# Written-out instruction orders for the prologue, the first, the second and the last three groups of a fused transformer layer

**Profile.** How to read it: one execution, slowest core, us unless ns; L and a number is a source line. 1 busy time by engine, 2 the same in 40 slices (tenths; PEclk the granted TensorE clock), 3 DMA queues, 4 the chain that set the end, 5 groups by cost and what they waited for, 6 DMA issues and landing times.

```text
span 1487.9 us, 43300 instructions
## 1 busy us (share of the span) xinstructions
PE 1339.9 (90%) x14340; PEld 1144.8 (77%) x14340; DVE 1195.3 (80%) x2479; ACT 1154.3 (78%) x2620; POOL 1055.5 (71%) x1274
## 2 busy tenths in 40 slices
PE   2688979999999999999999999999999999997523
PEld 1576858888888888888888888888888888886312
DVE  3666678989898888989898988889898989886434
ACT  2676758888888888888888888888988888885222
POOL 2565658787879697887878796968878787867130
PEclk9899989999999999999999999999999999999666
DMA  6364653646556564646565565646464655546121
GB/s 160 79 145 100 112 124 83 122 106 131 121 109 130 105 145 95 130 113 120 113 132 119 108 131 109 141 90 138 111 121 107 131 120 112 122 82 105 22 50 29
DMA packets 480961, 164.47 MB, mean 111 GB/s; under 512 B 427024, under 2 KB 478352, under 8 KB 480912
## 3 DMA queue, kind: packets, MB, share of 16 engines
q1 hardware_dynamic: 480912, 163.83, 52.6%
HBM read 50.51 MB, written 4.19 MB: 37 GB/s over the span
## 4 chain that ended last, share of the span: by engine, by line
PE 78%; DVE 6%; DMA 5%; ACT 3%; POOL 3%; issue 2%; SPq 2%; POOLq 0%; DVEq 0%; ACTq 0%
PE bank L1031 53%; PE bank L1068 7%; PE bank L1106 5%; PE bank L1168 3%; PE bank L1145 3%; PE bank L1181 2%; PE bank L1175 2%; DMA pT<-prob 2%; PE bank L1156 1%; PE bank L1134 1%; ACT E L734 1%; SPq L519 1%; DMA nT<-nb 1%; DMA turnedX<-halves 1%; POOL c_lo L595 1%
## 5 line engine op out<-in xcount | busy, mean ns | idle before, releaser
L615 POOL TENSOR_TENSOR prob<-E,prob 128x512 f16<-128x512 f32 x256 | 310.8, 1219 | 89.8 <-ACT prob L703 88.5
L1031 PE MATMUL bank<-pT,c_hi 128*128 128x256 f16 x2048 | 353.2, 275 | 21.9 <-DVE W L893 7.9
L601 POOL TENSOR_SCALAR E<-E,rden 128x256 f32<-128x256 f32 x512 | 254.5, 514 | 147.1 <-DVE rden L841 146.4
L1031 PE MATMUL bank<-c_hi,qp_hi 128*128 128x256 f16 x1024 | 281.3, 275 | 14.2 <-DVE qp_lo L820 6.2
L1031 PE MATMUL bank<-pT,c_lo 128*128 128x256 f16 x1024 | 281.7, 275 | 0.0
L1031 PE MATMUL bank<-c_hi,qp_lo 128*128 128x256 f16 x1024 | 281.0, 274 | 0.0
L1031 PE MATMUL bank<-c_lo,qp_hi 128*128 128x256 f16 x1024 | 280.9, 274 | 0.0
L734 ACT ACTIVATE E<-bank,nmax 128x256 f32<-128x256 f32 x512 | 235.8, 473 | 23.8 <-DVE nmax L836 23.1
L1031 PEld LDWEIGHTS bank<-pT,c_hi 128*128 128x128 f16 x2048 | 196.1, 99 | 55.8 <-issue 11.3
L820 DVE TENSOR_TENSOR o_lo<-bank,o_hi 128x512 f16<-128x512 f32 x256 | 172.6, 684 | 58.8 <-ACT o_hi L706 57.9
L703 ACT ACTIVATE prob<-E 128x512 f16<-128x512 f32 x256 | 160.8, 634 | 54.8 <-DMA pT<-prob 30.2
(11 more groups left out here) (148 smaller groups left out, 3384.9 us busy)
## 6 DMA issues: line engine op xcount, KB each, us to landing
cst<-in_ctx_n SPq DMA_DIRECT2D x64, 256.0 KB, 3.0
cst<-in_ctx_t SPq DMA_DIRECT2D x64, 256.0 KB, 3.3
xin<-in_x SPq DMA_DIRECT2D x16, 256.0 KB, 2.8
x<-in_x SPq DMA_DIRECT2D x16, 256.0 KB, 2.7
pT<-prob SPq DMA_TRANSPOSE x256, 3.1
kd<-k SPq DMA_DIRECT2D x128, 32.0 KB, 2.0
out_dram<-yo SPq DMA_DIRECT2D x16, 256.0 KB, 4.6
sT<-in_wq SPq DMA_DIRECT2D x4, 256.0 KB, 7.3
```

The costliest lines, as they stand in the source:

```text
L601: last = pool.tensor_scalar(E[:, slot, :, j, :], E[:, slot, :, j, :], rden[:, slot, j:j + 1], 1.0, ALU.mult, ALU.mult)
L615: pool.tensor_tensor(flat(prob[:, e[1] % NP, 1]), flat(E[:, e[1] % NE]), flat(prob[:, e[1] % NP, 0]), ALU.subtract).then_inc(p_low, 1)
L1031: last = pe.matmul(o, a, b, start=(k == 0), stop=(k == n - 1))
```

**Timings so far.**

| | us |
|---|---|
| median of 3 runs (1490.01 to 1491.14) | 1491.01 |
| the profiled execution's own time | 1489.69 |
| its span in the trace | 1487.9 |
| PE busy (share of the span) | 1339.9 (90%) |
| DVE busy | 1195.3 (80%) |
| ACT busy | 1154.3 (78%) |
| POOL busy | 1055.5 (71%) |

**Computes.**

```python
x = x + xattn(layernorm(x), ctx)     # q = x1@Wq, kv = ctx@Wkv, 16 heads of 64,
                                     # softmax(q k^T / 8) v, then @Wo + bo
x = x + attn(layernorm(x))           # 16 heads of 16, scores * d^-0.5 * |i-j|/64,
                                     # softmax, @v, layernorm(gamma, beta)
x = x + ffn(layernorm(x))
# ffn: h = bit_linear(x, w1); depthwise conv of width 3 along the sequence; silu;
#      bit_linear(h, w2)
# bit_linear: x rounded to 8 bits by its row's largest value, w to -1, 0, 1 by mean |w|,
#             then x @ w.T
# x: (64, 64, 256) f32; ctx: (64, 256, 256) f32; w1: (1024, 256); w2: (256, 1024)
```

**Patch.** PROLOGUE is ordered anew: the layernorm's X1a stands ahead of PAD and the weight pieces, and the splits of WQ 0 to 2, WK 0 to 3 and context blocks 0 and 1 stand ahead of q 0. Iteration 0 uses the new list FIRST, iteration 1 SECOND, iteration 15 a list of its own, and the lists of iterations 16 and 17 are rewritten. The weight events that used to be inserted behind DT and F events are members of FIRST and SECOND. Banks of iterations 0 and 15 go round in the order of use. ORDER, the loop's banks and every event's own instructions stay. The diff, with parts of the new lists left out:

```diff
 
 LAST = {
+    NG - 1: [
+        ("PV", -1), ("F1",), ("q", 2), ("qp", 1, 1), ("CX", 3), ("qp", 1, 2), ("LN", "F"), ("S", 1), ("qp", 1, 3),
+        ("out", 3), ("S", 2), ("S", 3), ("EX", 1), ("RC", 1), ("F1a",), ("EX", 2), ("F1b",), ("PH", 0), ("PL", 0),
...
+        ("PL", 5), ("qp", 3, 0), ("RC", 7), ("F3", 3), ("nD", "A"), ("EX", 9), ("PH", 6), ("PL", 6), ("DT", 5),
...
+        ("PH", 15), ("PL", 15), ("DT", 15), ("F6",), ("APV", 1), ("A7",), ("LN", "O"), ("out", 2), ("A7a",),
+        ("PV", 12), ("PV", 13), ("PV", 14), ("A7b",),
+    ],
     NG: [
-        ("PV", -1), ("F1",), ("LN", "F"), ("out", 3), ("F1a",), ("F1b",), ("RB",), ("y", 0), ("y", 1), ("A1",), ("LN", "A"), ("nH", "F"), ("nL", "F"), ("nD", "F"), ("F3", 0),
-        ("A1a",), ("nH", "A"), ("nL", "A"), ("nD", "A"), ("F3", 1), ("Aq",), ("Ak",), ("XB",), ("F3b", 0), ("F3b", 1), ("F3", 2), ("F3", 3),
-        ("F3b", 2), ("Av",), ("F3b", 3), ("AS", 0, 0), ("AS", 0, 1), ("AX", 0), ("F4", 0, 0), ("F4", 0, 1),
-        ("F4", 1, 0), ("F4", 1, 1), ("AH", 0), ("AL", 0), ("AD", 0), ("AS", 1, 0), ("F4b", 0), ("F4c", 0), ("F4b", 1),
-        ("AS", 1, 1), ("APV", 0), ("F5", 0), ("F4c", 1), ("AX", 1), ("F5", 1), ("AH", 1), ("AL", 1), ("AD", 1), ("F6",),
+        ("F1",), ("PV", -1), ("LN", "F"), ("out", 3), ("F1a",), ("F1b",), ("RB",), ("y", 0), ("nH", "F"),
+        ("nL", "F"), ("y", 1), ("A1",), ("LN", "A"), ("A1a",), ("nD", "F"), ("nH", "A"), ("nL", "A"), ("F3", 0),
+        ("F3", 1), ("F3b", 0), ("nD", "A"), ("Aq",), ("Ak",), ("F3b", 1), ("F3", 2), ("F3", 3), ("F3b", 2),
+        ("F3b", 3), ("Av",), ("AS", 0, 0), ("AS", 0, 1), ("F4", 0, 0), ("F4", 0, 1), ("F4", 1, 0), ("F4", 1, 1),
+        ("AX", 0), ("AH", 0), ("AL", 0), ("F4b", 0), ("AD", 0), ("F4c", 0), ("F4b", 1), ("AS", 1, 0), ("AS", 1, 1),
+        ("AX", 1), ("AH", 1), ("F5", 0), ("F4c", 1), ("F5", 1), ("AL", 1), ("APV", 0), ("AD", 1), ("F6",), ("XB",),
         ("APV", 1), ("A7",), ("LN", "O"), ("A7a",), ("A7b",),
     ],
     NG + 1: [
-        ("F1",), ("LN", "F"), ("F1a",), ("F1b",), ("nH", "F"), ("nL", "F"), ("nD", "F"), ("F3", 0), ("F3", 1), ("F3b", 0), ("F3b", 1), ("F3", 2), ("F3", 3),
-        ("F3b", 2), ("F3b", 3), ("F4", 0, 0), ("F4", 0, 1), ("F4", 1, 0), ("F4", 1, 1), ("F4b", 0), ("F4c", 0),
-        ("F4b", 1), ("F5", 0), ("F4c", 1), ("F5", 1), ("F6",),
+        ("F1",), ("LN", "F"), ("F1a",), ("F1b",), ("nH", "F"), ("nL", "F"), ("nD", "F"), ("F3", 0), ("F3", 1),
+        ("F3b", 0), ("F3b", 1), ("F3", 2), ("F3", 3), ("F3b", 2), ("F3b", 3), ("F4", 0, 0), ("F4", 0, 1),
+        ("F4", 1, 0), ("F4b", 0), ("F4c", 0), ("F4", 1, 1), ("F5", 0), ("F4b", 1), ("F4c", 1), ("F5", 1), ("F6",),
     ],
 }
 
 
-WEIGHTS = {
-    (0, 0): [("WQ", 3), ("LW", 0)],
-    (0, 2): [("W", 0), ("LW", 1)], (0, 6): [("W", 1), ("LW", 2)], (0, 10): [("W", 2), ("LW", 3)],
-    (1, 0): [("W", 3)],
-}
-
-QUANTIZE = {
-    ("F4", 1, 1): [("WS", 3), ("WT", 3), ("WU", 3), ("LW", 4), ("W", 4)],
-    ("F6",): [("WS", 4), ("WT", 4), ("WU", 4)],
-}
-
-PROLOGUE = [("X1",), ("LN", "X"), ("PAD",), ("WQ", 0), ("WK", 0), ("X1a",), ("nH", "X"), ("nL", "X"), ("nD", "X"), ("q", 0), ("C0", 0), ("WQ", 1), ("qp", 0, 0), ("qp", 0, 1),
-            ("q", 1), ("qp", 0, 2), ("qp", 0, 3), ("WK", 1), ("WQ", 2), ("S", 0), ("C0", 1), ("EX", 0), ("RC", 0),
-            ("C0", 2), ("qp", 1, 0), ("WK", 2), ("WK", 3), ("C0", 3)]
+PROLOGUE = [
+    ("X1",), ("LN", "X"), ("X1a",), ("PAD",), ("WQ", 0), ("nH", "X"), ("WK", 0), ("WK", 1), ("nL", "X"), ("C0", 0),
+    ("nD", "X"), ("C0", 1), ("WQ", 1), ("WK", 2), ("WK", 3), ("WQ", 2), ("q", 0), ("q", 1), ("qp", 0, 0),
+    ("qp", 0, 1), ("qp", 0, 2), ("qp", 0, 3), ("qp", 1, 0), ("C0", 2), ("C0", 3), ("S", 0), ("EX", 0), ("RC", 0),
+]
+
+FIRST = [
+    ("S", 1), ("qp", 1, 1), ("qp", 1, 2), ("EX", 1), ("RC", 1), ("S", 2), ("WQ", 3), ("PH", 0), ("X0",), ("X1",),
+    ("PL", 0), ("EX", 2), ("RC", 2), ("qp", 1, 3), ("LN", "X"), ("S", 3), ("DT", 0), ("PH", 1), ("PL", 1),
+    ("q", 2), ("q", 3), ("EX", 3), ("S", 4), ("S", 5), ("X1a",), ("PH", 2), ("PL", 2), ("qp", 2, 0), ("DT", 1),
+    ("PV", 0), ("EX", 4), ("LW", 0), ("DT", 2), ("nH", "X"), ("EX", 5), ("LX", 0), ("RC", 3), ("PH", 3), ("S", 6),
...
+    ("LX", 3), ("W", 2), ("LW", 3), ("PV", 14), ("EX", 16), ("CX", 2), ("RC", 16),
+]
+
+SECOND = [
+    ("qp", 1, 1), ("qp", 1, 2), ("S", 1), ("qp", 1, 3), ("PV", -1), ("CX", 3), ("q", 2), ("S", 2), ("PH", 0),
+    ("EX", 1), ("PL", 0), ("DT", 0), ("out", 3), ("EX", 2), ("RC", 1), ("S", 3), ("PH", 1), ("RC", 2), ("S", 4),
+    ("EX", 3), ("EX", 4), ("S", 5), ("W", 3), ("PL", 1), ("RB",), ("PH", 2), ("PL", 2), ("DT", 1), ("DT", 2),
...
+    ("qp", 4, 1), ("out", 1), ("APV", 0), ("PV", 12), ("CX", 0), ("PH", 15), ("AD", 1), ("PL", 15), ("DT", 14),
+    ("DT", 15), ("qp", 4, 2), ("qp", 4, 3), ("PV", 13), ("CX", 1), ("LX", 2), ("LX", 3), ("WS", 4), ("WT", 4),
+    ("WU", 4), ("APV", 1), ("A7",), ("LN", "O"), ("S", 16), ("qp", 5, 0), ("EX", 16), ("RC", 16), ("A7a",),
+    ("PV", 14), ("A7b",), ("out", 2), ("CX", 2),
+]
 
 STEP = ("S", "EX", "RC", "PH", "PL", "DT", "PV")
 
@@ -154,18 +213,11 @@
 
 
 def events(i):
-    out = []
-    for e in ORDER:
-        if present(e, i):
-            out.append(e)
-            if e[0] == "DT":
-                out += WEIGHTS.get((i, e[1]), [])
-        elif i == 1:
-            out += QUANTIZE.get(e, [])
-    return out
-
-
-LISTS = {-1: PROLOGUE} | {i: events(i) for i in (0, 1, 2, NG - 1)} | LAST
+
+    return [e for e in ORDER if present(e, i)]
+
+
+LISTS = {-1: PROLOGUE, 0: FIRST, 1: SECOND, 2: events(2)} | LAST
 FIRST_LOOP, END_LOOP = 2, NG - 1
 FULL = [e for e in LISTS[2] if e[0] in BANKED]
 
@@ -176,8 +228,8 @@
     BANK_OF[_e] = _n % 8 if _n < _eights else (_n - _eights) % 7
 BANK_OF[("WS", 3)] = BANK_OF[("F4", 1, 1)]
 BANK_OF[("WS", 4)] = BANK_OF[("F6",)]
-BANKS = {i: BANK_OF for i in (0, 1, 2, NG - 1)}
-for _i in (-1, NG, NG + 1):
+BANKS = {i: BANK_OF for i in (1, 2)}
+for _i in (-1, 0, NG - 1, NG, NG + 1):
     BANKS[_i] = {e: n % NBANK for n, e in enumerate(e for e in LISTS[_i] if e[0] in BANKED)}
 
 
```

**Outcome.** The kernel now needs 3.4% less time.

The changed kernel takes 1439.78 us (median of 4 runs, 1434.52 to 1442.56), beside 1490.51 us for the kernel before (4 runs, 1489.68 to 1491.14). The ratio is 0.9656, 95% interval 0.9627 to 0.9684: faster by 3.4%, 50.7 us. That lies 1.2 us under the range that was given, and the gain is 1.75 times the 29 us forecast.

A forecast was written before the change was run, and what follows sets the result against it. The TensorE was taken to bound the middle, chains of waits between engines the head and tail. Terms 9 + 10 + 5 + 5 = 29 us, 1491 - 29 = 1462 us; range 1441 to 1479, 8 times in 10.

The forecast's parts named there:

- The middle: Iterations 2 to 14, ruled by ORDER: bound by the TensorE and unchanged, so no gain was forecast there.
- Prologue: Before the first scores: weight and context splits move into the 12 us wait for the transposed rows; 9 us.
- Iterations 0 and 1: Spreading weight splits and quantisation that the TensorE waits behind recovers about a third of its idle time; 10 us.
- three stretches: Sampled stretches for iterations 0 and 1: TensorE idle 13.0, 5.0 and 10.7 us, at clocks of 0.81, 0.95 and 0.82.
- Tail: Iterations 15 and 16 and the last feed-forward chain: two terms of 5 us each.
- The 5 for iteration 16: Iteration 16: the new list normalises earlier, ahead of the transpose of the self attention's rows; 5 us.
- The other 5: The end of iteration 15 and the last feed-forward chain together give 5 us more.
- The rival: Handwritten orders add a cross-engine wait in iterations 0, 1 and 15, some 5 us each: about 1497 us; slower, chance 0.04.

**Why the prediction was too small.**

The direction held, the size did not: 29 us were forecast, 50.7 measured, and 1439.8 us lies just below the range of 1441 to 1479. The main cause of the outcome is that in iterations 0 and 1, the two behind the prologue, the weight events (loads of weights, the passes that split or quantise them) stood where they stopped the chain from scores to probabilities to products, and the new lists place them apart. With them put back into the changed kernel it took 1464.5 us, 24.7 us of the 50.7; spread in the kernel before, with nothing else altered, they gave 16.9 us. The new prologue alone gave 12.6 us. What lies between the kernel with the prologue alone (1478.6 us) and the one with the weight events put back (1464.5 us) is the new order of the steps, the banks and the lists of the tail, 14.1 us together.

- The middle, forecast as unchanged. Right: from the first to the last output store of the loop it took 978.0 us before and 978.1 after.
- Prologue, forecast 9 us. Nearly right. The first projection does start where it did (24.4 and 24.8 us), and the splits moved under the wait for the first transpose. From there to the first scores I expected about 9 us in place of 14.6; it took 10.5, and the first score reduction came 5.8 us earlier. With the new prologue alone it came 5.2 us earlier and iteration 0 was 5.8 us shorter, where two splits (5.18 us) no longer lay between its first and second score reductions. That makes 11.0 us by stages, 12.6 us by the times.
- Iterations 0 and 1, forecast 10 us: "about a third" of the idle time of three stretches. This is the step that failed: the term was mis-sized. The two iterations gave 37.1 us, about 5.8 of it the prologue's. The stretches held 28.7 us of TensorE idle time, the two iterations 34.6 us; three quarters of that went, 26.1 us, not a third, for which I had no reason. And idle time was not all: the clock of 0.91 and 0.93 rose to 0.97 and 0.96, and the same matmuls took about 10 us less. I quoted the low clocks and put no price on them. The largest hole cost twice, once as the hole, once as slow matmuls behind it: from 190 to 200 us the TensorE was busy for 3.3 us only, and the granted clock of the next 10 us was 0.59, so most of them ran at the lower of the two levels, 1.2 GHz and not 2.4.
- Why so much of it could go. Three waits made 18.2 of the 34.6 us (7.9, 5.9 and 4.4), and in the changed kernel the longest are two of 2.6 us. Part of the cause was in the queue of the SyncE, which issues loads and transposes in one order: four weight loads, each waiting for its buffer, held it for 26.1 us in all; in the changed kernel weight loads hold it 0.2 us. With only the loads moved behind the next transposes, and the pass that reads the last load moved with it, iteration 1 fell from 97.3 to 91.3 us and the kernel by 9.2; with all weight events spread but the steps left as they were, iteration 1 fell to 89.2 and the kernel by 16.9. With that pass alone moved iteration 1 fell to 95.2 only. So the 26.1 us in the queue were worth some 9 us of the kernel's time. The Trainium skill, DMA: Bandwidth & Descriptors, section "Anatomy of one DMA — SWDGE (gpsimd) path", says that DMA engines do not wait on semaphores, and that a semaphore wait happens on the issuing sequencer before dispatch. The trace agrees for SyncE's queue: the load waited 8.8 us there, and the transpose behind it, whose probabilities had been ready for 9 us, was issued 0.6 us after it.
- What the prediction named was half of this. It said that splits and quantisation stand in front of work that the TensorE waits for. In iteration 0 that is so: with the loads out of the way it fell by 2.6 us, with the passes spread too by 7.7. In iteration 1 a load that waited for such passes, and held up transposes that did not need them, cost more than the rest (load and the pass that reads it 6.0 of 8.1 us); the prediction has no such load.
- Order of the steps. I gave it no term. With the weight events in their old places the new steps, with the new banks, took 4.2 us less in iteration 0 and 4.4 less in iteration 1 than the old steps with the same prologue. Adding up: prologue 11.0, weight events spread in the old order 15.8, steps 8.6, together 35.4 of the 42.9 us gained up to the end of iteration 1. Most of the other 7.5 us shows in the weight events: under the new order they are worth 24.7 us by the times, not 16.9, and put back there they made a TensorE wait of 11.7 us. Which places in the new order of the steps matter was not tried.
- Banks. In the kernel before, they alone changed nothing that can be told from none (ratio 1.0013, interval 0.9999 to 1.0028).
- Tail, forecast 5 + 5 us; 6.6 measured. The 5 for iteration 16 were right: from the statistics of the self attention's input (1379.43 us before, 1337.24 after) to those of its output (1435.42 and 1386.44) it took 56.0 us before and 49.2 after. The transpose of the self attention's rows starts 6.2 us behind the first of these in place of 13.3. No run has the tail's lists alone, but each kernel with the old ones took 56.0 to 56.7 us here (six kernels), and the other one with the new ones, that with the weight events put back, 48.2. The other 5, for the end of iteration 15 and for the last feed-forward chain, were wrong: nothing came of iteration 15 (93.7 us from the loop's last store to those first statistics before, 94.3 after; 92.4 to 94.5 in the other kernels, with either list), and 0.4 us of what follows the second statistics (52.4 to 52.1). In iteration 15 the TensorE was busy for 84.9 of 93.7 us already. The two kernels with the new tail lists needed 192.6 and 189.8 us from the loop's last store to the final store, so the 6.6 us are good to about 3.

The chain of work that ended last, in the kernel before (start us, us, what; statA are the statistics of the self attention's input, statO those of its output):

```profile
1379.43 0.76 DVE statA L794 x2
...
1392.76 3.04 DMA turnedA<-halves
...
1435.42 0.76 DVE statO L794 x2
```

The same chain of the changed kernel:

```profile
1337.24 0.76 DVE statA L846 x2
...
1343.40 3.03 DMA turnedA<-halves
...
1386.44 0.76 DVE statO L846 x2
```

The rival, a new wait in each of iterations 0, 1 and 15 of some 5 us, did not come: the longest TensorE waits left in iterations 0 and 1 are two of 2.6 us, and iteration 15 took what it took before. Its 1497 us did not follow from its terms either: three times 5 us on 1491 are 1506.

**What to carry to other kernels.**

When one ordered list drives several engines, look at the queue that issues the DMAs as at an engine: here a load whose buffer was still being read held back the DMAs behind it, so it belongs behind those that are due. Size a hole by its idle time and by the slow matmuls after it, and count the idle time of the whole stage, not of a sample; here three waits were half of it, and most of it went, not a third. Work that nobody waits for yet (weight splits) goes where the engine is idle anyhow, and its effect may show in the stage behind it, as half of the new prologue's 11.0 us did. What a placement is worth depends on the order around it (16.9 us under the old one, 24.7 under the new).

**What the runs showed that I had not expected.**

- The pass that reads a load, moved alone, can bring almost nothing (2.1 us where 8 to 11 were expected), though the profile shows VectorE waiting 5.67 us there: a longer wait (10.13 us of ScalarE for a transpose) was there beside it, and stayed.
- The clock's share: some 10 of 37.1 us came as shorter matmuls. From the first score reduction to the loop's first output store the TensorE was busy for 228.4 us before and 218.5 after, with 2285 and 2282 matmuls. Over the whole page, with equal counts, it is 11.4 us, 2.5 of it in the prologue.
